# Cross-attention and expert kernel: query weight centred on the chip, input loaded transposed, weight conversions moved off GpSimd

## What was changed

The layer norm of the input no longer runs tile by tile. The query weight is centred over rows and columns on the chip before stage 2, the input comes in already transposed by a second load (2 MB), and the second norm's epsilon is made from the input's variance, so that its reciprocal root alone scales the query. The relu writes `qpT_sb` directly, and the constant is added by two more matmuls per tile. In the split of `w1` and of the last two `w2` units, VectorE does what GpSimd did. Three groups of matmuls on constants (`WARM`) are put around the slot matmuls.

```diff
+WARM = (40, 20, 12)
 # SyncE
+            for b in range(B):
+                sp.dma_start(xT_sb[:, b * TPB:(b + 1) * TPB], xqT[:, b * TPB:(b + 1) * TPB]).then_inc(xT_in[b], 16)
 # TensorE, ahead of stage 2
+            pe.wait_ge(wqrow_done, DC)
+            for c in range(DC):
+                last = nc.tensor.matmul(wqcol_ps[:, 0:D], const("ones"), wqr_sb[:, c, :], start=(c == 0), stop=(c == DC - 1))
+            last.then_inc(wqcol_done, 1)
 # TensorE, stage 2
-                    wait(pe, xT_done, s + 1)
+                    wait(pe, wqc_done, DC)
+                    wait(pe, xT_in[s // TPB], 16)
...
                     for c in range(DC):
+                        nc.tensor.matmul(att_ps[:, c * KVW:(c + 1) * KVW], eps_sb[:, :], batch[:, c, :], start=True, stop=False)
                         last = nc.tensor.matmul(att_ps[:, c * KVW:(c + 1) * KVW], qpT_sb[:, us, c * P:(c + 1) * P],
-                                                batch[:, c, :], start=True, stop=True)
+                                                batch[:, c, :], start=False, stop=True)
...
-                if live(t, NT):
-                    wait(pe, xn_done, t + 1)
-                    wait(pe, xT_done, t)
-                    transpose(xT_ps, xn_sb[:, u], DC, xTps_done)
 # TensorE, slot stage
                 if k % NT == 0:
+                    keep_busy(bank[2], WARM[k // NT])
                     pe.wait_ge(spread_done, k // NT + 1)
...
             last.then_inc(slots_done, 1)
+            keep_busy(bank[2], WARM[TOPK])
 # ScalarE, stage 2
-                    nc.scalar.copy(xT_sb[:, us], xT_ps[:, 0:D]).then_inc(xT_done, 1)
-                    norm(qn_sb[:, us], q_ps[us][:, 0:D], rs["q"][:, us], nmr["q"][:, us], qn_done)
+                    nc.scalar.mul(qn_sb[:, us], q_ps[us][:, 0:D], rs["q"][:, us]).then_inc(qn_done, 1)
-                    root("q", s, us, "eps_ln")
+                    root("q", s, us, q_eps[:, col(s)])
 # ScalarE, slot stage
-                nc.scalar.activation(unit(k), unit(k), ACT.Copy, scale=w_scale[:, k:k + 1]).then_inc(scaled_done, 1)
-                nc.scalar.copy(split2(k, 0, UNIT)[0], raw2(k, 0, UNIT)).then_inc(whi_done, 1)
+                for half in range(2):
+                    leading2(k, half, SPLIT + 2 * i + half)
 # GpSimd, stage 2
-                    nc.gpsimd.tensor_tensor(raw, raw, w_scale[:, col(i // 2)].to_broadcast([P, HALF]), ALU.mult).then_inc(scaled_done, 1)
-                    nc.gpsimd.tensor_tensor(lo[:, HALF:], unit(k)[:, HALF:], hi[:, HALF:], ALU.subtract).then_inc(wlo_done, 1)
 # GpSimd, slot stage
-                nc.gpsimd.tensor_tensor(lo, raw2(k, 0, UNIT), hi, ALU.subtract).then_inc(wlo_done, 1)
 # VectorE, ahead of stage 2
-            nc.vector.reciprocal(x_rs[:, :], x_std[:, :]).then_inc(xrs_done, 1)
+            nc.vector.tensor_reduce(wq_sum, wq_sb[:, :, :], AX.X, ALU.add).then_inc(wqsum_done, 1)
+            nc.vector.tensor_scalar(q_eps[:, :], x_mv[:, :, 1], EPS_IN, EPS_LN, ALU.add, ALU.mult).then_inc(qeps_done, 1)
+            nc.vector.tensor_scalar(wq_mean, wq_sum, 1.0 / D, None, ALU.mult).then_inc(wqmean_done, 1)
+            for c in range(DC):
+                nc.vector.tensor_scalar(wqr_sb[:, c], wq_sb[:, c], wq_mean[:, c:c + 1], None, ALU.subtract).then_inc(wqrow_done, 1)
+            for c in range(DC):
+                nc.vector.scalar_tensor_tensor(wq_sb[:, c], wqcol_ps[:, 0:D], -1.0 / D, wqr_sb[:, c],
+                                               ALU.mult, ALU.add).then_inc(wqc_done, 1)
 # VectorE, stage 2
-                    nc.vector.tensor_scalar(qpT_sb[:, us], qr_sb[:, us], EPS_K, None, ALU.add).then_inc(qpT_done, 1)
-                    shift("q", r, ur)
-                    nc.vector.tensor_scalar(xn_sb[:, u], xq_sb[:, col(t)].rearrange("p a d -> p (a d)"), x_mv[:, col(t), 0],
-                                            x_rs[:, col(t)], ALU.subtract, ALU.mult).then_inc(xn_done, 1)
-                if half == 0 and live(i, 2 * E):
-                    rest((i - half) // 2, 0, HALF, i)
+                if live(i, 2 * E):
+                    rest((i - half) // 2, half * HALF, (half + 1) * HALF, i)
 # VectorE, slot stage, after the carry of k == 0, and after gate_done
+                if k == 0:
+                    for half in range(2):
+                        rest2(2 * E - 2, half * HALF, (half + 1) * HALF, SPLIT + half)
...
+            for half in range(2):
+                rest2(2 * E - 1, half * HALF, (half + 1) * HALF, SPLIT + 2 + half)
```

More of the change, by code:

```diff
@@ L95, in constants, with build @@
     return c
-def build(nc, xq, xr, ctxT, maskT, wq, wkv, wd, gamma, beta, gbT, bd, gw, w1, w2, consts, out):
+def build(nc, xq, xqT, xr, ctxT, maskT, wq, wkv, wd, gamma, beta, gbT, bd, gw, w1, w2, consts, out):
     x2_rows = nc.dram_tensor("x2_rows", [N + P, 2 * D], F16).ap()
@@ L160, in build @@
         x_mv = sb("x_mv", [P, NT, 2])
-        x_std = sb("x_std", [P, NT])
-        x_rs = sb("x_rs", [P, NT])
+        q_eps = sb("q_eps", [P, NT])
+        eps_sb = sb("eps_sb", [P, P])
         def place(k):
@@ L171, in build @@
         att_sb = place(E + 4)
+        xT_sb = att_sb
         heads_sb = place(E + 6)
         work = sb("work", [P, 9, 2, D])
-        xn_sb, xT_sb, qn_sb, qr_sb, qpT_sb, head_sb, aT_sb, on_sb, x2T_sb = (work[:, i] for i in range(9))
+        qn_sb, qpT_sb, head_sb, aT_sb, on_sb, x2T_sb = (work[:, i] for i in (2, 4, 5, 6, 7, 8))
+        wq_sum, wq_mean, wqr_sb = work[:, 7, 0, 0:DC], work[:, 7, 0, DC:2 * DC], work[:, 8]
         squares = work[:, 0:4].rearrange("p i a d -> p (i a d)")
@@ L248, in build @@
         kv_ps, kvacc_ps = bank[0:4], bank[4:6]
-        xT_ps, q_ps, qT_ps, att_ps = bank[6], (bank[7], bank[2]), bank[0], bank[1]
+        wqcol_ps, q_ps, qT_ps, att_ps = bank[6], (bank[7], bank[2]), bank[0], bank[1]
         aT_ps, o_ps, x2T_ps, lg_ps = bank[4], (bank[5], bank[1]), bank[2], bank[3]
@@ L274, in build @@
         xb_done = sem("xb_done")
-        xq_in, xstat_done, xmv_done, xmvcopy_done, xstd_done, xrs_done = (
-            sem(n) for n in ("xq_in", "xstat_done", "xmv_done", "xmvcopy_done", "xstd_done", "xrs_done"))
+        xq_in, xstat_done, xmv_done, xmvcopy_done, qeps_done = (
+            sem(n) for n in ("xq_in", "xstat_done", "xmv_done", "xmvcopy_done", "qeps_done"))
+        xT_in = [sem(f"xT_in{i}") for i in range(B)]
+        wqsum_done, wqmean_done, wqrow_done, wqcol_done, wqc_done, eps_done = (
+            sem(n) for n in ("wqsum_done", "wqmean_done", "wqrow_done", "wqcol_done", "wqc_done", "eps_done"))
         spread_in = [sem(f"spread_in{i}") for i in range(B)]
[L279 to L282, removed]
+        q_done, qn_done, relu_q = (sem(n) for n in ("q_done", "qn_done", "relu_q"))
+        qTps_done, attps_done, den_done, z_done, att_done = (
+            sem(n) for n in ("qTps_done", "attps_done", "den_done", "z_done", "att_done"))
         head_done = sem("head_done")
@@ L431, in _ @@
                 if b == B - 1:
-                    sp.wait_ge(xTps_done, NT)
+                    sp.wait_ge(xmvcopy_done, B)
                     for e in (2, 3):
@@ L505, in _ @@
             pe.wait_ge(ident16_done, 1)
+            pe.wait_ge(eps_done, 1)
+            pe.wait_ge(wqrow_done, DC)
+            for c in range(DC):
+                last = nc.tensor.matmul(wqcol_ps[:, 0:D], const("ones"), wqr_sb[:, c, :], start=(c == 0), stop=(c == DC - 1))
+            last.then_inc(wqcol_done, 1)
             def step2(t, u):
@@ L519, in step2 @@
                         pe.wait_ge(vn_done, NT)
-                    wait(pe, xT_done, s + 1)
+                    wait(pe, wqc_done, DC)
+                    wait(pe, xT_in[s // TPB], 16)
                     wait(pe, qn_done, s - 1)
                     for c in range(DC):
-                        last = nc.tensor.matmul(q_ps[us][:, 0:D], xT_sb[:, us, c * P:(c + 1) * P], wq_sb[:, c, :],
+                        last = nc.tensor.matmul(q_ps[us][:, 0:D], xT_sb[:, s, c * P:(c + 1) * P], wq_sb[:, c, :],
                                                 start=(c == 0), stop=(c == DC - 1))
@@ L531, in step2 @@
                     wait(pe, kvsum_done, (b + 1) * DC)
-                    wait(pe, qpT_done, s + 1)
+                    wait(pe, relu_q, (s + 1) * DC)
                     wait(pe, att_done, s)
@@ L658, in _ @@
                 layer1(0, 0, w1_of, f)
-            pe.wait_ge(wlo_done, SPLIT + 2)
+            pe.wait_ge(wlo_done, SPLIT + 4)
             for j in range(ST):
@@ L670, in root @@
                 wait(act, mv_done[k], s + 1)
-                nc.scalar.activation(std[k][:, us], mv[k][:, us, 1:2], ACT.Sqrt, bias=const(eps)).then_inc(std_done[k], 1)
+                nc.scalar.activation(std[k][:, us], mv[k][:, us, 1:2], ACT.Sqrt, bias=eps).then_inc(std_done[k], 1)
             def sum_squares(k, before, need, count, dst=squares):
@@ L680, in roots, with leading @@
```

(72 more changed lines are left out.)

## The computation

```python
# x: (4, 512, 256)
x = x + xattn(layernorm(x), ctx, ctx, mask, wq, wk, wv, gamma, beta, dense_w, dense_b)
x = x + ffn(layernorm(x), gate_w, w1, w2)          # 8 experts, hidden 1024, top 2

def xattn(q, k, v, ...):
    qh = split_heads(layernorm(q @ wq, eps=1e-6) * gamma + beta)
    ...
    q_prime = relu(qh) + 1e-6
    kv = einsum('bhnd,bhne->bhde', k_prime, vh)
    z = 1 / (einsum('bhnd,bhd->bhn', q_prime, k_prime.sum(-2)) + 1e-6)
    att = einsum('bhnd,bhde,bhn->bhne', q_prime, kv, z)
    return layernorm(att @ dense_w + dense_b) * gamma + beta
```

## The kernel as it stood

| | us |
|---|---|
| median of 3 runs (507.0 to 511.28) | 510.39 |
| the profiled execution | 508.21 |
| its span in the trace | 506.4 |
| 75 to 142 us of the span (most of stage 2): VectorE busy | 61.02 of 67 |
| the same: TensorE, ScalarE, GpSimd busy | 46.60, 43.94, 42.29 |
| 229 to 262 us (slot stage): VectorE busy | 29.30 of 33 |
| the same: TensorE, ScalarE, GpSimd busy | 4.80, 13.13, 11.03 |

### Its profile

The page is one execution under the profiler, slowest core; times in us unless marked ns, Lnnn a source line. Parts: engine busy times, 40 slices in busy tenths (PEclk is TensorE's granted clock), DMA queues, the critical chain, the costliest instruction groups (busy, mean ns, idle before and its releaser), DMA issues. The chain is left out here.

```text
span 506.4 us, 11357 instructions
## 1 busy us (share of the span) xinstructions
PE 393.5 (78%) x3348; PEld 279.7 (55%) x3348; DVE 284.6 (56%) x826; ACT 213.1 (42%) x421; POOL 229.2 (45%) x281
## 2 busy tenths in 40 slices
PE   6776457765759787681129999999999999999980
PEld 2333234644535454441128777777777777777750
DVE  2899769899825589968963333433334333343330
ACT  0676635666764767646302223222232222322220
POOL 0454629576223436430722555455454555544421
PEclk9999758899878879955558999999999999999995
DMA  6888920011263111440001232322332223332221
GB/s 203 279 266 288 345 109 1 2 41 42 70 220 147 53 63 64 157 145 1 0 21 34 43 53 46 52 43 44 44 53 53 44 43 47 51 53 44 32 27 16
DMA packets 22609, 42.28 MB, mean 84 GB/s; under 512 B 3393, under 2 KB 17090, under 8 KB 21410
## 3 DMA queue, kind: packets, MB, share of 16 engines
q1 hardware_dynamic: 12770, 23.01, 13.6%
q0 software_dynamic: 7488, 10.23, 12.7%
q10 hardware_dynamic: 2304, 8.39, 5.2%
HBM read 29.95 MB, written 9.57 MB: 78 GB/s over the span
## 5 line engine op out<-in xcount | busy, mean ns | idle before, releaser
L1299 DVE SCALAR_TENSOR_TENSOR x_sb<-bank,x_sb 128x512 f16<-128x512 f32 x78 | 54.0, 692 | 143.6 <-ACT x_sb L834 143.6
L626 PE MATMUL bank<-x_sb,w_sb 128*128 128x128 f16 x624 | 124.2, 222 | 0.0
L624 PE MATMUL bank<-x_sb,w_sb 128*128 128x128 f16 x624 | 124.1, 222 | 0.0
L625 PE MATMUL bank<-x_sb,w_sb 128*128 128x128 f16 x624 | 123.6, 221 | 0.0
L834 ACT ACTIVATE x_sb<-bank 128x512 f16<-128x512 f32 x78 | 46.6, 597 | 180.4 <-PE bank L626 180.4
L635 PE MATMUL bank<-w_sb,x_sb 128*128 x312 | 118.8, 382 | 0.1
L942 POOL DMA_INDIRECT out<-x_sb,row_sb x39 | 62.1, 1593 | 59.6 <-DVE x_sb L1309 56.5
L636 PE MATMUL bank<-w_sb,x_sb 128*128 x312 | 85.0, 273 | 0.0
L624 PEld LDWEIGHTS bank<-x_sb,w_sb 128*128 x624 | 61.5, 99 | 41.2 <-issue 7.4
L625 PEld LDWEIGHTS bank<-x_sb,w_sb 128*128 x624 | 61.7, 99 | 3.1
L626 PEld LDWEIGHTS bank<-x_sb,w_sb 128*128 x624 | 61.4, 98 | 1.1
(11 more groups left out here) (170 smaller groups left out, 746.5 us busy)
## 6 DMA issues: line engine op xcount, KB each, us to landing
w_sb<-in_w ACTq DMA_DIRECT2D x16, 512.0 KB, 5.1
w_sb<-in_w SPq DMA_DIRECT2D x8, 1024.0 KB, 6.9
x_sb<-in_ctxT SPq DMA_DIRECT2D x16, 128.0 KB, 4.1
w_sb<-in_xq SPq DMA_DIRECT2D x4, 512.0 KB, 6.1
x_sb<-in_xr SPq DMA_DIRECT2D x1, 2048.0 KB, 10.1
w_sb<-w_sb SPq DMA_DIRECT2D x16, 128.0 KB, 2.4
out<-wkv_sb SPq DMA_DIRECT2D x16, 128.0 KB, 1.7
x_rows<-vgb_sb SPq DMA_DIRECT2D x16, 128.0 KB, 1.8
```

The lines of the kernel that those rows point to most:

```text
L624: nc.tensor.matmul(dst, w_hi, g_hi, start=(c == 0), stop=False)
L625: nc.tensor.matmul(dst, w_hi, g_lo, start=False, stop=False)
L626: last = nc.tensor.matmul(dst, w_lo, g_hi, start=False, stop=(c == DC - 1))
L1299: nc.vector.scalar_tensor_tensor(hT_sb[par][:, 1, a:b], hT_ps[par][half][:, :], 0.0, hT_sb[par][:, 0, a:b], ALU.max, ALU.subtract).then_in ...
```

## On the chip

The kernel now needs 3.6% less time.

The changed kernel took 492.07 us (median of 4 executions, 487.62 to 493.15) against 510.64 us for the kernel before in the same runs: a ratio of 0.964, interval 0.958 to 0.971. Its profiled execution took 487.62 us, the fastest of all, with a span of 485.8 us. That is 4.4 us under its median, and the profiled execution of the kernel before (508.21 us) is 2.4 us under its own; so the two traces differ by 20.6 us where the medians differ by 18.6, and flatter the change by 2 us.

What follows compares the result with a forecast made beforehand. The prediction took VectorE to bound the kernel where the change acts, partly by waiting while GpSimd works on weights. Its terms, -14 (stage 2) + 2 (ahead of it) - 5 (slot stage) - 1 (clock) = -18, gave 492 us, range 485 to 500.

Steps and rivals of the forecast that it cites:

- VectorE bounds, and part of its work is waiting: Stage 2 and slot stage: VectorE busy 61 of 67 us and 29 of 33, its instructions stretching while GpSimd handles weights.
- Stage 2, 14 us saved: Stage 2: three VectorE instructions fewer in each of 16 tiles, eight half-unit rests more; 14 us saved.
- the pace of about 3.4 us a tile: Stage 2: TensorE and ScalarE then bind at about 3.4 us a tile, where it was 4.3.
- The 29 us by which VectorE's work would drop: Stage 2: 37 us of instructions removed, added rests cost 10, present ones give back 2; VectorE drops by 29 us.
- Ahead of stage 2, 2 us lost: Before stage 2: weight centred in a chain VectorE, TensorE, VectorE, and 2 MB more loaded; 2 us lost.
- Slot stage, 5 us: Slot stage: second row and tile comparisons equal the first ones, 7.6 us back; two half rests cost 2.6; 5 us stay.
- That the last two rests hide behind the first gather: End of slot stage: VectorE's last two half rests hide behind the first gather.
- Constant matmuls let stage 4 start nearer full clock, 1 us: Start of stage 4: constant matmuls should let it start nearer full clock; 1 us saved.
- The 513 us given for no gain: Whole kernel: stretching not GpSimd's doing, rests 1.5 us or more, tile still 4.3, load late; within 1% 0.04, slower 0.02.
- the 5 us of a late load: Before stage 2, in the no-gain case: the transposed load delays stage 2 by 5 us.

## Afterwards

### Why the prediction was right, and where it was not

The main cause of the 18.6 us is that VectorE, which set the pace of stage 2 and of the slot stage, was held up while GpSimd ran elementwise instructions, and that the change took both GpSimd's weight work and three VectorE instructions per tile away. A tile of stage 2 went from 4.25 to 3.33 us, which is 13.8 us from the first to the last query product; the slot stage became 5.3 us shorter. The hold-up alone explains most of it: the kernel before, with only the `w1` conversions moved from GpSimd to VectorE and GpSimd's additions of beta spread over the tiles, took 495.56 us, 14.6 less than the kernel before, with the norm and the slot stage as they were. An estimate from the medians: less the 5.6 us that the slot stage's conversions are worth (497.65 against 492.07 with them put back), that kernel would take 490 us, where the whole change with the same spreading took 488.77. The centred weight and the transposed load, the larger part of the diff, would thus bring about 1 us on top, no more than these runs scatter.

**VectorE bounds, and part of its work is waiting: right.** With sixteen GpSimd instructions added that no instruction of the stage waits for, the changed kernel took 496.13 us, and a rest (the second fp16 part of half a weight unit, 128x1024) 1.86 instead of 1.26 us. With the `w1` conversions alone moved off GpSimd, the shift of one column fell from 0.90 to 0.15 us and the input norm from 0.89 to 0.36. The Trainium skill has a rule for this in "SBUF — State Buffer", section "SBUF: two separate sides": a VectorE instruction in a two-port mode, or one with two inputs in SBUF beside a GpSimd instruction that reads SBUF, takes a pair of ports that it shares with GpSimd by an exclusive lock, and whichever of the two starts first has the pair for its whole instruction. The trace agrees for a comparison with two inputs in SBUF that takes 4.60 us beside a GpSimd subtraction and 0.81 alone. It differs for an instruction of 8 columns, which waited through 16 GpSimd instructions in a row, 11.25 us, and not through one.

**Stage 2, 14 us saved: right in size, 13.8 in the trace, and in the pace of about 3.4 us a tile below which VectorE no longer sets it.** The account by causes was thinner than it looked: the removed instructions and the removed contention were added up, while each is nearly enough alone. With only GpSimd's `w1` conversions moved, a tile took 3.39 us with GpSimd silent beside it and 3.52 with its additions between the tiles; with everything changed except these conversions, 3.30. Below that, relief of VectorE buys no pace: in this last kernel it was busy 26.9 of 38 us, against 30.3 in the changed one at 3.33. That kernel took 492.71 us against 492.07, a comparison that also holds a difference in front of stage 2, told below. The 29 us by which VectorE's work would drop was too much: its busy time from the first to the last query product fell from 55.4 to 36.6 us. The means of the groups count time twice where an instruction that is held up overlaps its neighbours: between 76 and 142 us the ten groups add up to 68.7 us and the engine was busy 60.2. Which engine takes over was not tried. TensorE, busy 32.4 of 38 us with one constant product more per chunk, is the nearest to full; ScalarE, which the prediction named beside it, was busy 28.7, and the longest waits of TensorE for another engine there are for ScalarE to empty the query's bank, 5.5 us.

**Ahead of stage 2, 2 us lost: about right for the chain, but a larger effect was missed.** No query product waited for the transposed load. Undisturbed, VectorE's last input statistics to the first query product takes 6.7 us with the centring and 4.1 without. The step that failed is that nothing else changes there. GpSimd, no longer stopped by weight work after three additions, adds beta to all 16 tiles in one run of 11 us, just where VectorE centres the weight. In the profiled execution of the changed kernel the residual landed late enough for it to miss (68.7 us for the first product); in the trace of a variant whose code is the same up to there the burst met the centring, and the time from last statistics to first product was 9.7 us instead of 6.7. In the kernel before with only the `w1` conversions moved, one VectorE instruction stood 11.25 us in front of stage 2 beside the burst, and spreading the additions, one a tile, took it from 504.66 to 495.56 us. The same in the changed kernel gave 488.77 us against 492.07; their executions overlap, so these 3.3 us are likely, not shown. Part of the scatter is earlier still: stage 1's last statistics were copied between 62.0 and 65.8 us of the span, with and without the change, for a reason that was not looked into.

**Slot stage, 5 us: right.** The two comparisons fell from 6.15 and 4.60 us to the 2.28 and 0.81 of the first ones, two rests took 2.47 us between them, and the trace has 5.3 us; with GpSimd's conversion put back there alone, the kernel took 497.65 us. **That the last two rests hide behind the first gather: wrong by 1.3 us.** They do hide there, but they block GpSimd's copy for the second gather, on which the first expert product depends. The first expert product came 7.8 us behind the slot rows, where it was 6.5 before, and 6.5 again with VectorE's rests gone. Moving them behind the first two transpositions was not tried.

**Constant matmuls let stage 4 start nearer full clock, 1 us: wrong, nothing in the traces.** The granted clock in the first 5.2 us of expert products was 0.65 before and 0.65 after, between its two levels of 0.50 (1.2 GHz) and 1.00 (2.4 GHz). After the change too, TensorE stood idle for 4.3 us ahead of the first transposition, waiting for the gather; before it was 5.9 us. The constant matmuls go with a group of 16 slot products of 1.03 us instead of 1.75, but VectorE, in its own chain, reaches the slot rows no sooner for it. Leaving them out was not tried.

**Not in the prediction:** the stretch from the last query product to the router's sums was 3.0 us shorter (96.3 to 93.3). Its code is the same; the variants ran it in 93.8 to 96.8 us with the change's parts in and out, and in the kernel before TensorE had 8 us at a granted clock of 0.50 (1.2 GHz) in it, behind 8 us in which it was busy for 6.0, where the changed kernel had at least 0.77 in the middle of the stage. It is counted as scatter. The prediction's 492 us thus matched a median of 492.07 with two missed terms (1.3 and 1 us) and a burst of, likely, about 3 us on one side, and on the other the time that GpSimd's first three additions had cost before (2.41 against 0.36 us for one instruction) and this scatter. So part of the agreement is luck. The 513 us given for no gain does not follow from its terms: 510.39 us and the 5 us of a late load are 515 already.

### What to carry to other kernels

When a tiny VectorE instruction shows a mean many times its minimum, look at what GpSimd runs beside it, and take its stretch as the price of that work where VectorE sets the pace; with VectorE at 71% the same stretch cost nothing in the pace. Look at the single instructions too: of eight rests with a mean of 1.47 us, seven took 1.25 to 1.28 and one 2.97. Two remedies for the same full engine do not add up: each is worth only the distance to the next engine's pace. And when an engine is freed, ask what it will now do earlier; here a harmless set of additions became a burst on the critical chain, and one wait a tile took it off again (504.66 to 495.56 us in the kernel before with its weight work moved).

### What the hardware showed unexpectedly

A VectorE instruction of 128x8 took 11.25 us behind sixteen GpSimd additions of 0.68 us each without a gap, yet in another execution with the same burst VectorE's instructions got in one after the other at 0.7 to 0.9 us each; which of the two happens is open. The holding works both ways: GpSimd's copy of 128x1 took 1.22 us instead of 0.18 beside two VectorE rests. VectorE's instructions that read PSUM kept their times (0.42 us for the statistics) whatever GpSimd did.
